# Stacks of q and k filled by 24 copies inside SBUF for each image, in place of three stores to DRAM and twelve loads

## The chip, the cores and the metric

The kernel runs on one core of a Trainium2 chip. The metric is the device time of one launch in microseconds (us); the profile adds a span, from the first to the last instruction of one profiled execution.

## What is computed

One transformer block on four small images. Each image of 112 x 112 pixels is cut into 196 patches of 8 x 8 x 3, which are quantised and embedded as tokens of width 192 (784 tokens in all). Then follow attention with 12 heads of 16 and a mixture of 16 experts of which each token takes two.

```python
h = _L0_tok_ref(x, L0_tok_w, L0_tok_b)                       # quantised patch embedding
h = h + _L0_attn_ref(_layernorm(h), qkv_w, qkv_b, out_w, out_b)
h = h + _L0_ffn_ref(_layernorm(h), Wr, W1, b1, W2, b2)       # 16 experts, top 2

# inside _L0_attn_ref
qkv = (query @ qkv_w.T + qkv_b).reshape(b, n, 3, H, HD)      # H = 12, HD = 16
attn = softmax(einsum('bhqd,bhkd->bhqk', q, k) * HD ** -0.5)
x = einsum('bhqk,bhkd->bhqd', attn, v)
```

## The kernel before

The program for each engine is written out by hand, with semaphores between the engines. One list, made by `schedule()`, holds steps (kind, image, index), and each engine walks this list in order and does its own share of each step. What is behind a waiting instruction on an engine therefore waits too. The image is the unit of the attention part; the kinds of step that matter here are these.

- A1 turns the normalised tokens of an image (TensorE, L1008) and ScalarE copies them to `xnT` (L567). A2 multiplies them with the weights of q and k (TensorE, L1017; three tiles of 128 rows by 196 tokens). A3 does the same for v (L1031), which ScalarE copies to `vaug` (L576).
- q and k are needed more exactly than one bf16 number holds them, so each is split into three bf16 parts (`PARTS` = 3): part 0 is the rounded value, and S1 and S2 subtract a part from the sum in PSUM (TensorE, L1026), after which ScalarE rounds the rest to the next part. The rounding is `take_parts` (L554): two casts a part, one of tiles 0 and 1, one of tile 2. All parts of an image lie in one buffer, `parts`, so part 0 of the next image may be written only when the last image's parts have been taken away.
- B computes the scores with the queries on the partitions, for the maxima (TensorE L1046, VectorE L774), N turns the maxima (L1053, L783, L785), and C computes the scores with the keys on the partitions (L1065, L1068), followed by the exponential on ScalarE (L585) and the product with v (L995). B and C read two stacks, `qst` and `kst` (both in `room`), in which six blocks of 16 rows hold copies of the parts, in the pairing that `STACK` gives. The stacks have three slots, so that image 3 takes the slot of image 0.

In DRAM the tensor `parts_out` stands between `parts` and the stacks. SyncE's queue stores each part (L334, three stores an image) once its two casts are done, and then loads the blocks (L343): six for part 0, four for part 1, two for part 2, each [16, 12, 196], after the store of that part has landed. ScalarE waits at part 0 of image b for the three stores of image b - 1 (L551), and TensorE waits at the first B step of an image for all of its loads (L1038).

The list begins with A1, A2, A3, S1 and S2 of image 0, then the same of image 1, then B of image 0 with those steps of image 2 strewn in. C of image 0 follows with B of image 1, and with A1 (3), A2 (3), S1 (3) and S2 (3) of image 3 after C's indices 1, 3, 5 and 7. The stacks of image 3 are filled at step R, after C of image 0. SyncE's queue also loads the experts' weights in a ring (L323, L327, L328), from the attention part on; these are used from about 148 us.

Of the kernel before, what the change touches and what calls it, by code (L numbers as in the profile page):

```python
# [12 lines left out]
BF16 = mybir.dt.bfloat16  # L13
# [6 lines left out]
P = 128  # L20
IMG = 4
TP = 98
NQ = 2 * TP
NT = 2 * IMG
TOK = NT * TP
D = 192
KC = 96
H, HD = 12, 16
PARTS = 3

STACK = (((0, 1, 2), (3, 4), (5,)), ((0, 3, 5), (1, 4), (2,)))
TILES = 3
XW, YW = 2 * NQ, NQ
LOW = 32
NE, FF = 16, 768
# [67 lines left out]
def vit_block(nc, xp, wtok, tokb, wqkv, wout, wr, w1, w2, b2, consts, out):  # L105
    order = schedule()
# [12 lines left out]
    with ExitStack() as ctx:  # L119
# [3 lines left out]
        def sem(name):  # L123
            return ctx.enter_context(nc.semaphore(name))
# [2 lines left out]
        halves_out = nc.dram_tensor("halves_out", (2 * TOK + (EOG + 1) * CAP, D), F32, kind="Internal").ap()  # L127
        slots = nc.dram_tensor("slots", ((NE + NOV) * CAP, ROW), F32, kind="Internal").ap()


        parts_out = nc.dram_tensor("parts_out", (IMG, PARTS, 2 * D, NQ), BF16, kind="Internal").ap()

        con = sb("con", [P, C_N])
        x_sb = sb("x_sb", [TP, 2 * TOK])
# [103 lines left out]
        var_ready, rstd_ready = sem("var_ready"), sem("rstd_ready")  # L238

        part_ready, rest_ready, stack_in = sem("part_ready"), sem("rest_ready"), sem("stack_in")  # L240
        part_stored = [sem(f"part_stored{p}") for p in range(PARTS)]
        vaug_ready, minus_ready, ltb_ready, copied = (sem(n) for n in ("vaug_ready", "minus_ready", "ltb_ready", "copied"))
        mxp_ready, pick_ready = sem("mxp_ready"), sem("pick_ready")
        s_done, mx_ready = sem("s_done"), sem("mx_ready")
# [65 lines left out]
                        tile(i)  # L310


        @block.sync
        def _(sp):
            sp.dma_start(x_sb[0:KC, :], xp).then_inc(x_in, 16)
# [11 lines left out]
                sp.dma_start(ring2[:, r, :], w2[e]).then_inc(ring_in[r], 16)  # L327
                sp.dma_start(ringb[:, r, :], b2[e:e + 1, :].to_broadcast([P, D])).then_inc(ring_in[r], 16)  # L328

            def store_parts(b):  # L330

                for p in range(PARTS):
                    sp.wait_ge(part_ready, 2 * PARTS * b + 2 * p + 2)
                    sp.dma_start(parts_out[b, p].rearrange("(t p) n -> p t n", p=P),  # L334
                                 parts[:, p, :].rearrange("p (t n) -> p t n", t=TILES)).then_inc(part_stored[p], 16)

            def load_stacks(b):

                for p in range(PARTS):
                    sp.wait_ge(part_stored[p], 16 * (b + 1))  # L340
                    for i, stack in ((0, qst), (1, kst)):
                        for row in STACK[i][p]:
                            sp.dma_start(stack[HD * row:HD * (row + 1), b % 3, :, :],  # L343
                                         parts_out[b, p, D * i:D * (i + 1), :].rearrange("(f h) n -> f h n", h=H)
                                         ).then_inc(stack_in, 16)

            for kind, b, s in order:
                if kind == "S2":
                    store_parts(b)
                if kind == "S2" and b < 3:  # L350
                    load_stacks(b)
                if kind == "R":
                    sp.wait_ge(st_done, H * (b - 2))
                    load_stacks(b)
                if kind == "C" and s % 3 == 1:

                    sp.wait_ge(st_done, H * b + s)
                    if s % 2:
                        load_first(2 * b + s // 6)
                    else:  # L360
                        load_second(2 * b + s // 6)
                if kind == "E1" and b == 0:

                    sp.dma_start(halves_out[0:2 * TOK, :].rearrange("(t p) d -> p t d", p=TP),
                                 padrow[0:TP, 0, 0:D].unsqueeze(1).to_broadcast([TP, 2 * NT, D])
                                 ).then_inc(halves_zeroed, 16)
# [155 lines left out]
        def _(act):  # L522
# [21 lines left out]
            def take_parts(b, p):  # L544

                for i, (at, width) in enumerate(((0, XW), (XW, YW))):
                    if p == 0:
                        computed(act, "A2", b, i)
                        if b:
                            for q in range(PARTS):  # L550
                                act.wait_ge(part_stored[q], 16 * b)  # L551
                    else:
                        act.wait_ge(rest_ready, 2 * (PARTS - 1) * b + 2 * (p - 1) + i + 1)
                    nc.scalar.copy(parts[:, p, at:at + width],  # L554
                                   ps[:, bank_of("A2", b, i), 0:width]).then_inc(part_ready, 1)
                    if p == PARTS - 1:
                        act.wait_ge(part_ready, 2 * PARTS * b + 2 * p + i + 1)
                        act.sem_inc(freed_by("A2", b, i), 1)

            for kind, b, s in order:  # L560
# [6 lines left out]
                    nc.scalar.copy(xnT[0:KC, :, :], pb).then_inc(freed_by(kind, b), 1)  # L567
                if kind in ("A2", "S1", "S2"):
                    take_parts(b, ("A2", "S1", "S2").index(kind))
                if kind == "A3":  # L570
                    computed(act, kind, b)
                    if b == 0:
                        act.wait_ge(pool_set, 4)
                    if b >= 3:
                        act.wait_ge(pv_done, H // GROUP * (b - 2))
                    nc.scalar.copy(vaug[:, b % 3, :, :, 0:HD],  # L576
                                   ps[0:TP, bank_of(kind, b), 0:2 * D].rearrange("p (t h d) -> p t h d", t=2, h=H)
                                   ).then_inc(freed_by(kind, b), 1)
# [366 lines left out]
        def _(pe):  # L945
# [54 lines left out]
            for kind, b, s in order:  # L1000
# [33 lines left out]
                if kind == "B":  # L1034

                    n = H * b + s
                    if s == 0:
                        pe.wait_ge(stack_in, 16 * 12 * (b + 1))  # L1038
                    if n == 0:
                        pe.wait_ge(h_ready, IMG)  # L1040
                    if n >= 2:
# [236 lines left out]
```

## Time and profile before

| what | before |
|---|---|
| median of three runs | 255.24 us (253.79 to 257.86) |
| the profiled execution | 252.97 us |
| its span | 251.1 us |
| TensorE busy | 208.9 us (83%) |
| VectorE busy | 102.6 us (41%) |
| ScalarE busy | 89.4 us (36%) |
| DMA moved | 39.67 MB, mean 158 GB/s |
| mean granted TensorE clock | 0.891 |

PE is TensorE, PEld its weight loads, DVE VectorE, ACT ScalarE, POOL GpSimd and SP SyncE; SPq and ACTq are the instructions by which SyncE and ScalarE issue DMAs. "Idle before" an instruction is the time in which its engine did nothing ahead of it, with what ended that. The granted clock of a stretch is given as a share of TensorE's full speed. The first 148 us are embedding, attention and routing, and the rest is nearly all the experts, in which TensorE is busy almost without a break.

### The profile page before, as it was taken

What the parts mean: (1) busy time and instruction counts of PE and PEld (TensorE: products, weight loads), DVE (VectorE), ACT (ScalarE), POOL (GpSimd) and SP (SyncE); (2) the same over time, 40 slices, a digit from 0 to 9 for tenths busy, and PEclk for the clock granted to TensorE, in tenths of its full rate; (3) what the DMA queues carried; (4) which work ended last, traced back from release to release, by engine and by line L of the source; (5) the groups of instructions that cost most, each with busy time, mean ns of one, the idle gap of its engine ahead of it and who ended that gap; (6) DMA issues with size and microseconds to landing.
All of it is one profiled execution on the core that took longest, in us unless ns stands there. A gap on an engine that the chain in (4) does not pass through costs nothing.

```text
span 251.1 us, 4097 instructions
## 1 busy us (share of the span) xinstructions
PE 208.9 (83%) x1463; PEld 166.0 (66%) x1467; DVE 102.6 (41%) x328; ACT 89.4 (36%) x226; POOL 59.4 (24%) x80
## 2 busy tenths in 40 slices
PE   0398868797988995998869789969999999999940
PEld 0256646673766774565635249968998999999940
DVE  0688126545675673323543105511112143252155
ACT  2233334365453344343213005513534354354400
POOL 6012100000010052042035410373565441122100
PEclk9999999799996597558995599997999999999995
DMA  7993657789778984554001044488898954000063
GB/s 187 298 219 71 133 133 165 141 202 253 169 220 240 328 213 127 147 163 144 0 0 51 26 133 147 124 285 252 242 294 250 272 168 149 16 18 29 22 198 90
DMA packets 26395, 39.67 MB, mean 158 GB/s; under 512 B 8308, under 2 KB 20967, under 8 KB 26375
## 3 DMA queue, kind: packets, MB, share of 16 engines
q1 hardware_dynamic: 20150, 33.46, 48.4%
q10 hardware_dynamic: 3920, 3.15, 5.8%
q0 software_dynamic: 2304, 2.80, 3.6%
q8 instruction: 12, 0.20, 0.3%
q14 instruction: 9, 0.07, 0.1%
HBM read 30.20 MB, written 10.40 MB: 162 GB/s over the span
## 4 chain that ended last, share of the span: by engine, by line
PE 69%; DVE 13%; DMA 6%; issue 4%; SPq 3%; ACT 2%; POOL 1%; another core or an unknown queue 0%; POOLq 0%; ACTq 0%; DVEq 0%
PE ps L1178 17%; PE ps L1192 11%; PE ps L951 7%; PE ps L1065 4%; PE ps L995 4%; PE ps L1046 4%; PE ps L1068 4%; PE ps L1097 3%; PE ps L1017 3%; DVE mx L774 2%; DMA wt_sb<-wtok 2%; SPq L343 2%; PE ps L1111 2%; PE ps L1082 2%; PE ps L1031 2%
## 5 line engine op out<-in xcount | busy, mean ns | idle before, releaser
L630 ACT ACTIVATE room<-ps,ring 128x128 f32<-128x128 f32 x96 | 35.2, 369 | 58.8 <-PE ps L1178 51.7
L1178 PE MATMUL ps<-room,ring 96*128 96x128 f32 x384 | 46.9, 278 | 2.7 <-issue 2.1
L1178 PEld LDWEIGHTS ps<-room,ring 96*128 96x128 f32 x384 | 45.4, 193 | 3.9 <-issue 3.8
L774 DVE TENSOR_REDUCE mx<-ps 98x2 f32<-98x392 f32 x48 | 26.1, 564 | 26.7 <-PE ps L1046 26.2
L1192 PE MATMUL ps<-ring,room 128*128 128x192 f32 x192 | 35.5, 333 | 0.7 <-ACT room L630 0.6
L1192 PEld LDWEIGHTS ps<-ring,room 128*128 128x128 f32 x192 | 31.7, 194 | 1.6 <-ACT room L630 1.1
L481 POOL DMA_INDIRECT halves_out<-room x15 | 14.9, 994 | 49.8 <-DVE room L917 48.3
L951 PE MATMUL ps<-con 128*128 128x512 bf16 x79 | 23.8, 454 | 1.8 <-DVE room L827 1.6
L820 DVE COPY room<-ps 96x256 f32<-96x256 f32 x16 | 6.7, 419 | 43.1 <-PE ps L1139 24.3
L444 POOL TENSOR_TENSOR rstd<-var,power 98x2 f32<-98x2 f32 x8 | 5.6, 706 | 77.9 <-DVE var L699 77.9
L474 POOL DMA_INDIRECT slots<-rows,slotu x16 | 15.7, 982 | 26.7 <-issue 16.6
L1065 PE MATMUL ps<-room 96*98 96x196 bf16 x96 | 19.7, 294 | 2.7 <-DVE mxp L785 2.4
L1046 PE MATMUL ps<-room 96*98 96x196 bf16 x96 | 17.9, 282 | 2.5 <-DMA room<-parts_out 1.7
L1068 PE MATMUL ps<-mxp,pick_room 128*98 128x392 bf16 x48 | 19.1, 398 | 0.0
L1046 PEld LDWEIGHTS ps<-room 96*98 96x98 bf16 x96 | 10.8, 137 | 11.2 <-DVE mx L774 4.5
L585 ACT ACTIVATE x_sb<-ps 98x392 f32<-98x392 f32 x24 | 11.9, 498 | 16.2 <-PE ps L1068 16.0
L951 PEld LDWEIGHTS ps<-con 128*128 128x128 bf16 x83 | 9.2, 114 | 12.6 <-issue 5.8
L1065 PEld LDWEIGHTS ps<-room 96*98 96x98 bf16 x96 | 12.1, 152 | 7.0 <-DVE mxp L785 3.4
L585 ACT ACTIVATE prob_more<-ps 98x392 f32<-98x392 f32 x24 | 12.0, 499 | 13.3 <-PE ps L1068 11.0
L490 POOL DMA_INDIRECT slots<-rows,room x16 | 15.5, 968 | 5.1 <-issue 5.1
L875 DVE TENSOR_TENSOR room<-ps,ringb 128x192 f32<-128x192 f32 x16 | 5.7, 357 | 23.0 <-PE ps L1192 19.9
L554 ACT CAST parts<-ps 128x392 bf16<-128x392 f32 (+1 forms) x24 | 9.2, 408 | 10.7 <-DMA parts_out<-parts 5.1
(165 smaller groups left out, 253.4 us busy)
## 6 DMA issues: line engine op xcount, KB each, us to landing
ring<-w SPq DMA_DIRECT2D x17, 579.0 KB
ring<-w SPq DMA_DIRECT2D x17, 576.0 KB
room<-parts_out SPq DMA_DIRECT2D x48, 73.5 KB, 2.8
parts_out<-parts SPq DMA_DIRECT2D x12, 147.0 KB, 4.4
ringb<-b SPq DMA_DIRECT2D x17, 96.0 KB
slots<-padrow ACTq DMA_DIRECT2D x4, 388.0 KB, 11.4
halves_out<-padrow SPq DMA_DIRECT2D x1, 1176.0 KB
slots<-padrow ACTq DMA_DIRECT2D x1, 1164.0 KB, 15.2
```

Of the source, the lines that this page charges most:

```text
L474: nc.gpsimd.indirect_dma_start(slots, bass.IndirectOffsetOnAxis(slotu[:, b, k, i:i + 1], axis=0), rows[k][:, 2 * b + i, :], None, bounds_c ...
L481: nc.gpsimd.indirect_dma_start(halves_out, bass.IndirectOffsetOnAxis(xs[:, e, ROW - 1:ROW].bitcast(U32), axis=0), eog[:, e % EOG, :], None ...
L490: nc.gpsimd.indirect_dma_start(slots, bass.IndirectOffsetOnAxis(extra_slot[:, k, e:e + 1], axis=0), rows[k][:, e, :], None, bounds_check=( ...
L585: nc.scalar.activation(prob(n), ps[0:TP, 2 + n % 2, 0:2 * NQ].rearrange("p (k n) -> p k n", k=2), ACT.Exp, scale=HD ** -0.5).then_inc(exp_ ...
L630: nc.scalar.activation(hT[:, m, :], ps[:, (FC * e + m) % 4, 0:CAP], ACT.Gelu, bias=ring2[:, e % RING, FC * D + m:FC * D + m + 1]).then_inc ...
L774: V.tensor_reduce(mx[:, i // 6, 2 * (i % 6):2 * (i % 6) + 2], ps[0:TP, n % 2, 0:2 * NQ].rearrange("p (h n) -> p h n", h=2), AX, ALU.max).t ...
L951: mm(ps[:, bank, :], con[:, 0:64].bitcast(BF16), con[:, 0:256].bitcast(BF16), start=True, stop=True)
L1046: last = mm(ps[0:TP, n % 2, NQ * j:NQ * (j + 1)], qst[:, b % 3, hd, TP * qt:TP * (qt + 1)], kst[:, b % 3, hd, :], start=True, stop=True)
L1065: mm(ps[0:TP, 2 + n % 2, NQ * kt:NQ * (kt + 1)], kst[:, b % 3, s, TP * kt:TP * (kt + 1)], qst[:, b % 3, s, :], start=(kt == 0), stop=False ...
L1068: last = mm(ps[0:TP, 2 + n % 2, 0:2 * NQ].rearrange("p (k n) -> p k n", k=2), pick[:, s, :], mxp[:, b % 2, :].unsqueeze(1).to_broadcast([P ...
L1178: last = mm(ps[:, (FC * e + m) % 4, 0:CAP], ring1[:, r, FF * k + P * m:FF * k + P * (m + 1)], xsT[:, side(e), k, :], start=(k == 0), stop= ...
L1192: last = mm(ps[:, 4 + side(e), 0:D], hT[:, m, :], ring2[:, r, D * m:D * (m + 1)], start=(m == 0), stop=(m == FC - 1))
```

## The change

`parts_out`, its stores and its loads are gone. A new function `restack` issues, for each part of each image, DMAs that read `parts` in SBUF and write the stacks in SBUF. To make that possible, the host orders the rows of the q and k weights differently: heads 0 to 7 of q, heads 8 to 11 of q, heads 0 to 3 of k, heads 4 to 11 of k, each group with its 16 features outermost. Such a group lies within one tile of `parts` (at partitions 0 to 127, 0 to 63, 64 to 127 and 0 to 127), and one copy brings it to 16 partitions of a stack. So each block of a stack takes two copies, one of 8 heads and one of 4 heads: 24 an image, 12 for part 0, 8 for part 1 and 4 for part 2.

Image 0's part 1 is issued by ScalarE (`ON_ACT`), after its last casts of that image; all others are issued by SyncE. ScalarE now waits at part 0 of image b for all copies of image b - 1 (`stack_in`), in place of that image's stores, since the copies read `parts` itself. What is computed, the casts, and all that TensorE and VectorE execute are unchanged.

```diff
+PIECES = (((0, 0, 0, 8), (1, 0, 8, 4)), ((1, P // 2, 0, 4), (2, 0, 4, 8)))
 TILES = 3
+RESTACKS = 24
+ON_ACT = 0, 1
...
-        parts_out = nc.dram_tensor("parts_out", (IMG, PARTS, 2 * D, NQ), BF16, kind="Internal").ap()
...
+        def restack(eng, b, p):
+
+            for i, stack in ((0, qst), (1, kst)):
+                for tile, at, head, heads in PIECES[i]:
+                    eng.wait_ge(part_ready, 2 * PARTS * b + 2 * p + 1 + tile // 2)
+                    made = parts[at:at + HD * heads, p, NQ * tile:NQ * (tile + 1)]
+                    for row in STACK[i][p]:
+                        eng.dma_start(stack[HD * row:HD * (row + 1), b % 3, head:head + heads, :], made
+                                      ).then_inc(stack_in, 16)
...
-            def store_parts(b):
+            def load_stacks(b):
 
                 for p in range(PARTS):
-                    sp.wait_ge(part_ready, 2 * PARTS * b + 2 * p + 2)
-                    sp.dma_start(parts_out[b, p].rearrange("(t p) n -> p t n", p=P),
-                                 parts[:, p, :].rearrange("p (t n) -> p t n", t=TILES)).then_inc(part_stored[p], 16)
-
-            def load_stacks(b):
-
-                for p in range(PARTS):
-                    sp.wait_ge(part_stored[p], 16 * (b + 1))
-                    for i, stack in ((0, qst), (1, kst)):
-                        for row in STACK[i][p]:
-                            sp.dma_start(stack[HD * row:HD * (row + 1), b % 3, :, :],
-                                         parts_out[b, p, D * i:D * (i + 1), :].rearrange("(f h) n -> f h n", h=H)
-                                         ).then_inc(stack_in, 16)
+                    if (b, p) != ON_ACT:
+                        restack(sp, b, p)
 
             for kind, b, s in order:
-                if kind == "S2":
-                    store_parts(b)
                 if kind == "S2" and b < 3:
                     load_stacks(b)
...
                         if b:
-                            for q in range(PARTS):
-                                act.wait_ge(part_stored[q], 16 * b)
+                            act.wait_ge(stack_in, 16 * RESTACKS * b)
...
+                if (kind, b) == ("S2", ON_ACT[0]):
+                    restack(act, *ON_ACT)
...
-                        pe.wait_ge(stack_in, 16 * 12 * (b + 1))
+                        pe.wait_ge(stack_in, 16 * RESTACKS * (b + 1))
```

On SyncE's queue, at the place of image 0, there stood these rows (`room` holds the stacks; `part_ready` counts the casts):

```order
L334 DMA parts_out<-parts 128x3x196 [waits part_ready] x3
L343 DMA room<-parts_out 16x2352 [waits part_stored0]
L343 DMA room<-parts_out 16x2352 x5
L343 DMA room<-parts_out 16x2352 [waits part_stored1]
L343 DMA room<-parts_out 16x2352 x3
L343 DMA room<-parts_out 16x2352 [waits part_stored2]
L343 DMA room<-parts_out 16x2352
```

There now stand these, for image 0 without its part 1, and the rows of images 1, 2 and 3 hold part 1 as well:

```order
L321 DMA room<-parts 16x8x196 [waits part_ready]
L321 DMA room<-parts 16x8x196 x2
L321 DMA room<-parts 16x4x196 [waits part_ready]
L321 DMA room<-parts 16x4x196 x2
L321 DMA room<-parts 16x4x196 [waits part_ready]
L321 DMA room<-parts 16x4x196 x2
L321 DMA room<-parts 16x8x196 [waits part_ready]
L321 DMA room<-parts 16x8x196 x2
L321 DMA room<-parts 16x8x196 [waits part_ready]
L321 DMA room<-parts 16x4x196 [waits part_ready] x2
L321 DMA room<-parts 16x8x196 [waits part_ready] x2
```

The second of the two in the last row is image 1's first. SyncE issues 16 DMAs for image 0 where it issued 15, and 24 for each other image where it issued 15, and nothing on this queue waits for a store any more.

On ScalarE, between the last casts of image 0 and part 0 of image 1, there stood these rows:

```order
L554 CAST parts<-ps 128x196 [waits part_ready,rest_ready]
L567 COPY xnT<-ps 96x392 [waits part_ready,misc_ready]
L554 CAST parts<-ps 128x392 [waits part_stored1,part_stored2,part_stored0,misc_ready]
```

There now stand these (L551 and L564 are L554 and L567 of before):

```order
L551 CAST parts<-ps 128x196 [waits part_ready,rest_ready]
L321 DMA room<-parts 16x8x196 [waits part_ready]
L321 DMA room<-parts 16x8x196
L321 DMA room<-parts 16x4x196 [waits part_ready]
L321 DMA room<-parts 16x4x196
L321 DMA room<-parts 16x4x196 [waits part_ready]
L321 DMA room<-parts 16x4x196
L321 DMA room<-parts 16x8x196 [waits part_ready]
L321 DMA room<-parts 16x8x196
L564 COPY xnT<-ps 96x392 [waits part_ready,misc_ready]
L551 CAST parts<-ps 128x392 [waits stack_in,misc_ready]
```

Eight DMA issues have come in ahead of the copy to `xnT` of image 1, and the cast of part 0 waits for `stack_in` where it waited for the three stores.

## Rows read from the trace of the kernel before

**Rows 1.** The page: the span.
```profile
span 251.1 us, 4097 instructions
```

**Rows 2.** The chain that ended last, 20 to 50 us: start us, us, what.
```profile
26.45 0.48 SPq L343
...
32.41 2.91 DMA room<-parts_out
```

**Rows 3.** Timeline, 19 to 50 us: start, us, engine, line, operation, [idle before].
```profile
20.20 2.26 PE L1017 MATMUL ps<-xnT,wqkv_sb 128*128 128x196 f32 x12
21.83 0.49 ACT L554 CAST parts<-ps 128x392 bf16<-128x392 f32 x1 [1.68 <-PE ps L1017]
25.10 0.92 ACT L554 CAST parts<-ps 128x392 bf16<-128x392 f32 x2 [0.21 <-PE ps L1026]
26.20 0.48 ACT L567 COPY xnT<-ps 96x392 f32<-96x392 f32 x1 [0.18 <-ACT parts L554]
26.45 6.38 SPq L343 DMA_DIRECT2D room<-parts_out  x12
26.73 2.26 PE L1017 MATMUL ps<-xnT,wqkv_sb 128*128 128x196 f32 x12 [1.18 <-ACT xnT L567]
29.59 0.71 ACT L554 CAST parts<-ps 128x392 bf16<-128x392 f32 x2 [2.92 <-DMA parts_out<-parts]
32.22 1.46 PE L951 MATMUL ps<-con 128*128 128x512 bf16 x6
35.36 0.37 PE L1046 MATMUL ps<-room 96*98 96x196 bf16 x2 [1.69 <-DMA room<-parts_out]
38.78 0.71 ACT L554 CAST parts<-ps 128x392 bf16<-128x392 f32 x2 [2.18 <-DMA parts_out<-parts]
40.73 0.41 PE L1026 MATMUL ps<-parts,minus 128*128 128x392 bf16 x2
```

**Rows 4.** Timeline, 50 to 80 us, the casts of image 3 and after.
```profile
51.49 0.49 ACT L554 CAST parts<-ps 128x392 bf16<-128x392 f32 x1 [1.03 <-PE ps L1017]
...
52.49 1.01 ACT L585 ACTIVATE prob_more<-ps 98x392 f32<-98x392 f32 x2
...
53.83 0.33 PE L1065 MATMUL ps<-room 96*98 96x196 bf16 x2
...
59.80 0.33 PE L1053 MATMUL ps<-con,mx 98*12 98x98 f32 x2 [0.41 <-DVE mx L774]
...
64.15 6.38 SPq L343 DMA_DIRECT2D room<-parts_out  x12
...
77.58 0.86 PE L1046 MATMUL ps<-room 96*98 96x196 bf16 x4
```

**Rows 5.** Issues at L343, 36 to 43 us: duration ns min/median/max, first and last start; landing.
```profile
L343 SPq DMA_DIRECT2D room<-parts_out x12: 320/420/425, 37.0 to 42.0; - x12
...
DMA to landing us min/median/max: 2.4/2.6/2.8
```

**Rows 6.** The same, 45 to 52 us.
```profile
L343 SPq DMA_DIRECT2D room<-parts_out x12: 319/420/855, 45.6 to 51.1; - x12
...
DMA to landing us min/median/max: 2.8/3.4/3.9
```

**Rows 7.** Timeline, 0.5 to 3.6 us: issues of both queues.
```profile
0.72 0.42 ACTq L523 DMA_DIRECT2D con<-consts  x1
...
1.85 0.60 ACTq L526 DMA_DIRECT2D rowb<-tokb  x1
```

**Rows 8.** Windows: length, busy us by engine (count), granted clock, DMA share, GB/s.
```profile
33.70:35.40 1.70, 0.04 (x1) 0.04 (x1) 0.00 (x0) 0.00 (x0) 0.00 (x0) 1.00 0.96 236
41.00:45.70 4.70, 2.52 (x16) 1.09 (x14) 4.12 (x9) 1.59 (x5) 0.00 (x0) 1.00 0.79 176
45.70:50.00 4.30, 4.28 (x27) 3.91 (x28) 2.09 (x4) 2.01 (x5) 0.00 (x0) 0.60 0.72 123
```

**Rows 9.** The page, DMA issues: count, KB each, median us to landing.
```profile
room<-slots SPq DMA_DIRECT2D x2, 97.0 KB, 2.0
```

More of the change, by code:

```diff
@@ L240, in vit_block @@
         part_ready, rest_ready, stack_in = sem("part_ready"), sem("rest_ready"), sem("stack_in")
-        part_stored = [sem(f"part_stored{p}") for p in range(PARTS)]
         vaug_ready, minus_ready, ltb_ready, copied = (sem(n) for n in ("vaug_ready", "minus_ready", "ltb_ready", "copied"))
@@ L1253 @@
     order = np.arange(3 * D)
-    order[:2 * D] = order[:2 * D].reshape(2, H, HD).transpose(0, 2, 1).reshape(-1)
+    heads = order[:2 * D].reshape(2 * H, HD)
+    order[:2 * D] = np.concatenate([heads[i:j].T.reshape(-1) for i, j in ((0, 8), (8, H), (H, 16), (16, 2 * H))])
     qkv_w, qkv_b = a["L0_attn_qkv_w"][order], a["L0_attn_qkv_b"][order]
```

## The prediction

> **What bounds the kernel now.** I read the chain of waits first, then the timeline of all engines around the fillings of the stacks, the statistics of the DMA issues, and the windows.
>
> The chain runs through SyncE's queue in one place only, from the first load of image 0's stacks to the landing of the last [rows 2]. TensorE waits there for 1.69 us, its one wait for a stack: it is through with everything ahead of B at 33.68 (32.22 + 1.46) and begins B at 35.36 [rows 3]. Twice more the path through DRAM shows on ScalarE: part 0 of image 1 waits 2.92 us and part 0 of image 2 waits 2.18 us for the last image's stores [rows 3]. The second of these costs little, since S1 of image 2 on TensorE (40.73) starts 1.24 us after that part's casts are done (38.78 + 0.71 = 39.49) [rows 3]. At image 3 the casts come right behind TensorE (51.49) and wait for no store [rows 4].
>
> So the time before is not far from what this part would take without any stacks to fill: the ceiling of the gain is the 1.69 us, and a little behind it. After image 3's parts nothing is near: its stacks are loaded from 64.15 to 70.53 and first read at 77.58 [rows 4].
>
> **What the change removes.** Three stores an image and their landing. From the end of part 2's casts of image 0 (25.10 + 0.92 = 26.02) to the landing of the last load (32.41 + 2.91 = 35.32) it took 9.3 us [rows 2, 3]. TensorE, VectorE and the casts keep their work.
>
> **What one copy costs its queue.** Twelve loads in a row started 5.0 us from first to last, so 0.455 us each, of which 0.42 is the issue [rows 5]. Other batches had a slower issue among them: 6.38 us for twelve is 0.53 each, twice [rows 3, 4], and 45.6 to 51.1 is 0.50 each [rows 6]. A copy inside SBUF with 128 short pieces has no row. From below the fastest load issue gives 0.32 + 0.04, from above 0.60 (ScalarE's second issue, beside SyncE's) [rows 5, 7]. ScalarE's first issue took 0.42, like SyncE's [rows 7]. I take 0.48 a copy on either queue, between the clean batch and the mean of the four (0.50).
>
> **What it costs to land.** The loads that wrote the same blocks took 2.4 to 2.8 us from issue [rows 5], 3.4 in the middle of image 2's batch [rows 6], and other loads to SBUF 2.0 [rows 9]. I take 2.4, with 2.0 and 3.4 as ends. The data are no limit: 24 copies move 903 KB (2 x 6 blocks of 16 x 12 x 392 bytes), at 236 GB/s with the DMA engines 96% busy [rows 8] 3.8 us, under the 11.5 us that 24 issues take.
>
> **Image 0.** SyncE can start at 22.35, when the first cast has ended (21.83 + 0.49) [rows 3]. Part 0's twelve copies last until 28.1, part 2's four start by 29.55 and land at 31.95. ScalarE issues its eight from 26.05 (26.02, its casts' end), until 29.9. Its last starts at 29.4 and lands at 31.8. So the stack is full at 32.0, 3.3 us sooner. But the eight issues stand ahead of image 1's `xnT`, whose copy moves from 26.20 to 29.95. From `xnT` to A2 it is 0.53 us, from A2's start to the end of TensorE's work ahead of B 6.95 us (26.73 to 33.68) [rows 3]. A2 begins at 30.5, and B at 37.45, where it began at 35.36: 2.1 us later, though its stack lies ready. Here the cover is gone that before hid `xnT` and A2 of image 1 beneath the stores' wait.
>
> **Image 1.** Part 0's cast needs A2's first tiles (1.63 us after its start, 20.20 to 21.83 [rows 3]) and image 0's copies: 32.1, the two meet. The cast ends at 32.6. Then SyncE issues 24: the last starts 23 x 0.48 = 11.0 us later and lands at 32.6 + 11.0 + 2.4 = 46.05.
>
> **Image 2.** ScalarE's cast of part 0 now waits for all 24 of these copies, to 46.1, where it started at 38.78 [rows 3]. TensorE, whose order is fixed, comes to S1 of image 2 at about 40.73 + 2.1 = 42.8 and stands until 46.65: 3.8 us of waiting, and it is 5.9 us late. B of image 0 with its maxima, N and all of C are behind. The next 24 copies are issued from 46.6 and are in at 46.6 + 11.0 + 2.4 = 60.0.
>
> **Image 3.** Its part 0 waits for them, to 60.1, where it was cast at 51.49 [rows 4]: 8.6 us late. Behind it on ScalarE are its second cast and the exponentials of C's indices 4 and 5. The casts take 0.71 together [rows 3], so the first exponential starts at about 60.9 and ends at 61.4, and TensorE's C index 6, which needs its bank, begins at 61.45 instead of 53.83 [rows 4]. So 7.6 us remain of the 8.6. This is the term that decides. The losses of images 0 to 2 are contained in it and are not added.
>
> **After that** I let the shift stand. The copies of image 3 go out from about 67.4 (59.8 + 7.6: N of image 1 stands right behind C of image 0), the last starts 11 us later and has landed by 81; they are wanted at 77.58 + 7.6 = 85.2 [rows 4]. Nobody waits for `parts` again. The ring's loads behind them move back, but their weights are used from 148 us on.
>
> **The sum.** Span 251.1 + 7.6 = 258.7 [rows 1]. The profiled execution was 1.87 us longer than its span, so its time would be 260.6. The median of the runs before, 255.24, lies 2.3 above the profiled one; against it the forecast is 262.8 us.
>
> **Where a rule and the rows differ.** Each copy holds its queue for 0.42 us and more by the load rows [rows 5], while its data, 903 KB / 24 at 236 GB/s [rows 8], take 0.16. In this case issuing sets the pace. The Trainium skill, in "DMA: Bandwidth & Descriptors", section "Issuing engines are not separate DMA queues", says that issuing from several engines saves only sequencer time, "which is usually small relative to the DMA itself". By that rule the number of copies would not matter, and the first rival below would be the outcome.
>
> **The rivals.**
> *Not slower: only the data and the landing count.* If a copy held its queue for no longer than its data take, 0.16 us, image 0's stack would be full at about 29, and the next two images' 24 copies (3.8 + 2.4 us after the first cast) before their successors need `parts`. Only the removed wait would be left, for 251.1 - 1.7 = 249.4, or 253.5 against the median. For it: the shorter path. Against it: no load issue in 48 took under 0.32. It decides from a pitch of 0.31 down: 23 pitches and 2.4 + 0.5 of landing and cast, twice after 32, then end at the old 52.1. For image 0 alone it needs 0.22, since eight of ScalarE's issues must end by 27.8. Chance 5%.
>
> *Within 2%: cheap issues and landings.* With 0.36 and 2.0, `parts` comes free for image 2 at about 41.9 and for image 3 at 52.7. C index 6 is nearly on time, and B's 1.1 us of delay remains: 252.2, or 256.3. Values between this and mine, and any slack of the later stages that I miss, lie here too. Chance 17%.
>
> *Slower still: the two queues hinder each other, and landings are long.* With 0.60 a copy at image 0, 0.53 after it and 3.4 to land, image 0's stack is in at 34.8, image 1's at 50.9, image 2's at 66.5, and C index 6 is 14 us late: 265, or 269 against the median. For it: ScalarE's 0.60 [rows 7] and the 3.4 of image 2's loads [rows 6]. Chance 13%.
>
> *The clock.* After a stretch in which TensorE was busy 2.52 of 4.70 us, the granted clock was 0.60 over the next 4.30 us [rows 8], between its levels of 1.2 and 2.4 GHz. The new waits are longer (3.8 us at image 2, and another before S1 of image 3). A low clock between them is hidden by the wait for image 2's copies; one after 61 us adds 1 to 3 us. It widens each case and is none by itself.
>
> **How the numbers follow.** My forecast (+5 to +10 us) has 65%, the rivals 5, 17 and 13. The time is 262.8. A range of 258 to 268 leaves out about 12% below, at the cheap end, and 8% above, at the dear one; it holds my case and the nearer parts of its neighbours. A change under 2% (5.1 us) is about what a measurement of this kernel cannot tell from none. Slower by over 2% is my forecast and the dear rival, 78%. Within 2% are the cheap case and 2 points of the first rival, 19%. The other 3 points are faster by over 2%: the ceiling of 1.7 us alone doesn't reach that, only together with a higher clock in the middle.
>
> **What would show it.** In the profile after: copies on SyncE's queue at about 0.48 us each, 24 in 11 to 12 us; B of image 0 starting near 37.4; S1 of image 2 near 46.6 behind a wait of ScalarE for DMA; the cast of image 3's part 0 near 60; from there all rows about 7.6 us later. The prediction is wrong if the issues come closer than 0.36 us, if the landing is far from 2.4, if ScalarE's wait at image 2 is short, or if later stages give the time back.

## The result and the profile after

The change made the kernel slower. The ratio of the times, after to before, is 1.085 with a 95% interval of 1.077 to 1.093. The medians of ten runs each are 277.72 us after and 258.69 before. Runs over 1.5% above the fastest of their kernel are left out of the ratio, and the others average 276.1 and 254.5. So 21.6 us were lost where 7.6 were forecast, and the range, up to 268, didn't hold the time.

| what (starts in us) | before | after |
|---|---|---|
| span of the profiled execution | 251.1 us | 276.5 us |
| span of a second profiled execution | 253.2 us | 273.8 us |
| one issue of a load or copy, median | 0.42 us | 0.595 us |
| B of image 0 starts | 35.36 | 41.65 |
| cast of part 0 of image 2 | 38.78 | 53.21 |
| cast of part 0 of image 3 | 51.49 | 71.32 |
| N of image 1 | 59.80 | 80.88 |

The page of the kernel after, its span, busy times and the group of ScalarE's casts, which answer to [rows 1]:

```profile
span 276.5 us, 4127 instructions
...
PE 218.0 (79%) x1463; PEld 173.5 (63%) x1467; DVE 102.6 (37%) x328; ACT 89.0 (32%) x226; POOL 59.4 (21%) x80
...
L551 ACT CAST parts<-ps 128x392 bf16<-128x392 f32 (+1 forms) x24 | 9.2, 410 | 24.7 <-DMA room<-parts 20.9
```

The page of the kernel before has the same group so:

```profile
L554 ACT CAST parts<-ps 128x392 bf16<-128x392 f32 (+1 forms) x24 | 9.2, 408 | 10.7 <-DMA parts_out<-parts 5.1
```

TensorE executes the same 1463 matmuls. What is new is 20.9 us in which ScalarE's casts waited for DMA, where they waited 5.1 before.

The timeline of the kernel after, 19 to 60 and 59 to 84 us (start, us, engine, line, operation, idle before), which answers to [rows 3, 4]. The first row ends where its view does. The row at 72.48 is C's index 6 of image 0, at 53.83 before:

```profile
22.31 37.70 SPq L321 DMA_DIRECT2D room<-parts  x50
...
26.10 5.24 ACTq L321 DMA_DIRECT2D room<-parts  x8
31.45 0.48 ACT L564 COPY xnT<-ps 96x392 f32<-96x392 f32 x1 [5.45 <-issue]
31.98 4.29 PE L1016 MATMUL ps<-xnT,wqkv_sb 128*128 128x196 f32 x12 [6.46 <-ACT xnT L564]
35.71 0.91 ACT L551 CAST parts<-ps 128x392 bf16<-128x392 f32 x2 [3.79 <-DMA room<-parts]
...
41.65 0.34 PE L1045 MATMUL ps<-room 96*98 96x196 bf16 x2
...
53.21 0.71 ACT L551 CAST parts<-ps 128x392 bf16<-128x392 f32 x2 [10.37 <-DMA room<-parts]
53.75 0.67 PE L1025 MATMUL ps<-parts,minus 128*128 128x392 bf16 x2 [6.61 <-ACT parts L551]
...
71.32 0.71 ACT L551 CAST parts<-ps 128x392 bf16<-128x392 f32 x2 [6.72 <-DMA room<-parts]
71.86 0.57 PE L1025 MATMUL ps<-parts,minus 128*128 128x392 bf16 x2 [3.38 <-ACT parts L551]
...
72.48 0.56 PE L1064 MATMUL ps<-room 96*98 96x196 bf16 x2
...
80.88 0.33 PE L1052 MATMUL ps<-con,mx 98*12 98x98 f32 x2 [0.41 <-DVE mx L773]
```

The row at 31.45 shows ScalarE's eight issues ahead of image 1's tokens. The three casts of part 0 stand 17.5 and 18.1 us apart. From 22.3 to 69.6 SyncE's queue issues all 64 copies of images 0 to 2, with only two real pauses. It stops for 3.3 us behind image 0's and for 2.3 us behind image 1's, until the last copy has landed and the next cast is done. N of image 1 is 21.1 us late (80.88 for 59.80), so nearly all of the 21.6 us is lost ahead of it. The issues of the kernel after, 20 to 35 us and 34 to 50 us, answer to [rows 5]:

```profile
L321 SPq DMA_DIRECT2D room<-parts x16: 592/602/752, 22.3 to 32.3; - x16
L321 ACTq DMA_DIRECT2D room<-parts x8: 605/614/705, 26.1 to 30.7; - x8
...
DMA to landing us min/median/max: 2.0/2.3/3.3
...
L321 SPq DMA_DIRECT2D room<-parts x22: 547/596/601, 36.2 to 49.6; - x22
...
DMA to landing us min/median/max: 1.9/2.1/2.3
```

22 issues started 13.4 us from first to last: 0.64 each. In the median landing is as short as expected.

### The profile page after: what moved, and what is told of

Its sections match the earlier page's. It is cut to its first block, busy times and chain, and to the rows that moved or that the text cites. A ratio compares the mean times of both kernels' runs of the same rounds, so it can differ in the third digit from the quotient of the medians.

```text
span 276.5 us, 4127 instructions
## 1 busy us (share of the span) xinstructions
PE 218.0 (79%) x1463; PEld 173.5 (63%) x1467; DVE 102.6 (37%) x328; ACT 89.0 (32%) x226; POOL 59.4 (21%) x80
## 4 chain that ended last, share of the span: by engine, by line
PE 58%; DVE 10%; SPq 9%; DMA 7%; issue 6%; ACT 3%; POOL 3%; ACTq 2%; another core or an unknown queue 1%; POOLq 0%; DVEq 0%
PE ps L1177 17%; PE ps L1191 10%; SPq L321 8%; PE ps L994 4%; PE ps L950 4%; PE ps L1064 4%; PE ps L1067 3%; PE ps L1045 3%; PE ps L1016 2%; DMA wt_sb<-wtok 2%; POOL slots L472 2%; PE ps L1030 2%; PE ps L1096 2%; ACTq L321 2%; DMA room<-parts 2%
## 5 line engine op out<-in xcount | busy, mean ns | idle before, releaser
L1177 PE MATMUL ps<-room,ring 96*128 96x128 f32 x384 | 48.8, 286 | 2.5 <-ACT room L629 1.5
L1177 PEld LDWEIGHTS ps<-room,ring 96*128 96x128 f32 x384 | 47.6, 201 | 3.5 <-issue 1.9
L1191 PE MATMUL ps<-ring,room 128*128 128x192 f32 x192 | 36.1, 334 | 1.6 <-ACT room L629 1.4
L1064 PE MATMUL ps<-room 96*98 96x196 bf16 x96 | 21.0, 310 | 2.4 <-DVE mxp L784 2.3
L950 PE MATMUL ps<-con 128*128 128x512 bf16 x79 | 21.3, 415 | 1.8 <-DVE room L826 1.6
L1067 PE MATMUL ps<-mxp,pick_room 128*98 128x392 bf16 x48 | 20.8, 433 | 0.0
L1045 PE MATMUL ps<-room 96*98 96x196 bf16 x96 | 20.1, 313 | 0.3 <-DVE mx L773 0.2
L1045 PEld LDWEIGHTS ps<-room 96*98 96x98 bf16 x96 | 12.6, 157 | 10.0 <-issue 4.6
L1064 PEld LDWEIGHTS ps<-room 96*98 96x98 bf16 x96 | 12.9, 160 | 6.8 <-DVE mxp L784 3.5
L551 ACT CAST parts<-ps 128x392 bf16<-128x392 f32 (+1 forms) x24 | 9.2, 410 | 24.7 <-DMA room<-parts 20.9
L1016 PE MATMUL ps<-xnT,wqkv_sb 128*128 128x196 f32 x48 | 11.5, 401 | 6.6 <-ACT xnT L564 6.5
L950 PEld LDWEIGHTS ps<-con 128*128 128x128 bf16 x83 | 8.5, 105 | 10.5 <-issue 2.2
```

The source lines that it names most:

```text
L950: mm(ps[:, bank, :], con[:, 0:64].bitcast(BF16), con[:, 0:256].bitcast(BF16), start=True, stop=True)
L1016: last = mm(ps[:, bank_of(kind, b, i), NQ * n:NQ * (n + 1)], wqkv_sb[:, k, P * tile:P * (tile + 1)], xnT[:, k, :], start=(n == 0 and k == ...
L1045: last = mm(ps[0:TP, n % 2, NQ * j:NQ * (j + 1)], qst[:, b % 3, hd, TP * qt:TP * (qt + 1)], kst[:, b % 3, hd, :], start=True, stop=True)
L1064: mm(ps[0:TP, 2 + n % 2, NQ * kt:NQ * (kt + 1)], kst[:, b % 3, s, TP * kt:TP * (kt + 1)], qst[:, b % 3, s, :], start=(kt == 0), stop=False ...
L1067: last = mm(ps[0:TP, 2 + n % 2, 0:2 * NQ].rearrange("p (k n) -> p k n", k=2), pick[:, s, :], mxp[:, b % 2, :].unsqueeze(1).to_broadcast([P ...
L1177: last = mm(ps[:, (FC * e + m) % 4, 0:CAP], ring1[:, r, FF * k + P * m:FF * k + P * (m + 1)], xsT[:, side(e), k, :], start=(k == 0), stop= ...
```

## Experiments

Every ratio below is to the kernel before, run beside it on the same chip, and behind it stands its 95% interval. The experiments ran in three batches, each with its own runs of the kernel before, so ratios of different batches compare less well than the rows of the traces. The theory: time goes by issues in a row on one queue, and the late freeing of `parts` hands each image's loss to the next. The rivals: the issues alone matter (no hand-over), the transfers themselves are slow, or TensorE's clock.

**What one issue costs (p_issue).** This kernel does none of the block's work. `s` is in SBUF, `src` and `room` are in DRAM, `d` are destinations in SBUF; eight DMAs of a form, then a wait for all.

```diff
+series(sp, 0, lambda t: sp.dma_start(d[0][blk(t), :, :], src[16 * t:16 * t + 16, 0:8 * N]))   # L43
+series(sp, 1, lambda t: sp.dma_start(d[1][blk(t), :, :], s[:, 0:N]))                          # L44: a copy of 8 heads
+series(sp, 2, lambda t: sp.dma_start(d[2][blk(t), 0:4, :], s[0:64, 0:N]))                     # L45: a copy of 4 heads
+series(sp, 3, lambda t: sp.dma_start(d[3][blk(t), :, :], s[0:16, 0:8 * N]))                   # L46
+series(sp, 4, lambda t: sp.dma_start(d[4][:, t, :], s[:, 0:N]))                               # L47
+series(sp, 5, lambda t: sp.dma_start(d[5][blk(t), :, :], src[:, 0:N]))                        # L48
...
+series(sp, 12, lambda t: sp.dma_start(room[t], s[:, 0:N]))                                    # L53
+series(sp, 7, lambda t: sp.dma_start(d[7][blk(t), 0:4, :], src[16 * t:16 * t + 16, 0:4 * N])) # L54
```

L49 and L51 read 16 rows of 8 separate pieces of 196 (from DRAM and from SBUF); L55 (SyncE) and L65 (ScalarE) are L44 on both queues at once, L68 is L44 on ScalarE's queue alone.

> This kernel does none of the block's work: it only issues series of eight DMAs of one form, each series after the last one has landed, and writes zeros. In the kernel after, a copy held its queue for 0.595 us (pitch 0.64) where a load of the kernel before held it for 0.42. Theory A, the two sides are cut differently (128 rows of 196 against 16 x 8 x 196): about 0.60 for that form from SBUF and from DRAM alike, 0.42 for 128x196 to 128x196, for 16x1568 to 16x1568 inside SBUF and for 16x8x196 to 16x8x196. Theory B, a source in SBUF costs more whatever its form: 0.60 for each copy inside SBUF, 0.42 for each load from DRAM. Theory C, the number of pieces: 0.60 for each form with 128 pieces, 0.42 for 16 pieces, and between them for 64. Theory D, both queues at once slow each other: 0.42 on one queue alone, 0.60 only in the series in which ScalarE issues beside SyncE. Landing: 2.0 to 2.3 us for copies inside SBUF, as in the kernel after.

The issues of p_issue by line: duration in ns (min/median/max), first and last start.

```profile
L43 SPq DMA_DIRECT2D d<-src x8: 396/420/420, 3.5 to 6.7; - x8
...
L44 SPq DMA_DIRECT2D d<-s x8: 590/598/672, 8.6 to 13.2; - x8
...
L45 SPq DMA_DIRECT2D d<-s x8: 547/594/596, 15.4 to 19.8; - x8
...
L46 SPq DMA_DIRECT2D d<-s x8: 572/589/591, 21.8 to 26.2; - x8
...
L47 SPq DMA_DIRECT2D d<-s x8: 518/602/612, 28.4 to 32.8; - x8
...
L48 SPq DMA_DIRECT2D d<-src x8: 598/599/647, 34.7 to 39.3; - x8
...
L49 SPq DMA_DIRECT2D d<-src x8: 560/598/600, 41.8 to 46.3; - x8
...
L53 SPq DMA_DIRECT2D room<-s x8: 358/432/432, 55.5 to 58.8; - x8
...
L54 SPq DMA_DIRECT2D d<-src x8: 319/422/422, 60.7 to 64.2; - x8
...
L55 SPq DMA_DIRECT2D d<-s x8: 598/600/611, 66.0 to 70.5; - x8
DMA to landing us min/median/max: 2.5/4.2/4.8
L65 ACTq DMA_DIRECT2D d<-s x8: 584/624/841, 66.1 to 70.8; - x8
```

In the medians there are two prices on SyncE's queue and none between. 0.42 to 0.43 us: transfers with DRAM on one side whose rows lie in one run each, as many on one side as on the other. 0.59 to 0.60: every copy from SBUF to SBUF, also that of 16 long rows to 16 long rows (L46) and that of equal shapes (L47), and a load from DRAM of 128 short rows into 16 long ones (L48) or of 16 rows of separate pieces (L49). So theories A and B each hold in part, and a copy that has both properties pays once (L44). Theory C falls: L46 moves 16 pieces at 0.589 and L53 moves 128 at 0.432. Theory D falls for the issue (0.598 and 0.600), but not for the landing, which rises from 2.2 to 4.2 us when both queues issue.

**The late freeing alone (b_war).** The kernel before; only ScalarE's wait is the new one.

```diff
-                            for q in range(PARTS):
-                                act.wait_ge(part_stored[q], 16 * b)
+                            act.wait_ge(stack_in, 16 * LOADS * b)      # LOADS = 12
```

> The kernel before, in which ScalarE waits at part 0 for the last image's twelve loads and not for its three stores, as it waits for the copies in the kernel after. Stores, loads and their number are unchanged. My theory, that freeing parts late is what carries the loss from image to image: part 0 of image 1 cast at 35.4 instead of 29.6, that of image 2 at about 48 instead of 38.8, that of image 3 at about 61 instead of 51.5, and 8 us longer than before in all. Rival, the loss comes from the dearer and more numerous issues alone and the wait only shows them: within 2 us of the kernel before.

Ratio 1.027 (0.999 to 1.054). The timeline of b_war, 25 to 70 us:

```profile
35.41 0.71 ACT L554 CAST parts<-ps 128x392 bf16<-128x392 f32 x2 [8.51 <-DMA room<-parts_out]
...
46.48 0.71 ACT L554 CAST parts<-ps 128x392 bf16<-128x392 f32 x2 [5.45 <-DMA room<-parts_out]
...
59.27 0.48 ACT L554 CAST parts<-ps 128x392 bf16<-128x392 f32 x1 [1.64 <-PE ps L1017]
...
67.58 0.33 PE L1053 MATMUL ps<-con,mx 98*12 98x98 f32 x2 [0.42 <-DVE mx L774]
```

The first cast is where it was expected, the second 1.5 us sooner, and image 3's waits for TensorE alone. N of image 1 is 7.8 us late (59.80 before). The interval of the time holds 1, so the time alone doesn't rule the rival out. The trace does: ScalarE waits 8.51 and 5.45 us for the loads, and the delay behind it is 7.8 us even with twelve cheap loads.

**The same with 24 cheap loads (b_split_war).** The stores stay, and each load is cut in two. Number and wait are those of the kernel after, the price is a load's.

```diff
+                            for head, heads in ((0, 8), (8, 4)):
+                                made = parts_out[b, p, D * i:D * (i + 1), :].rearrange("(f h) n -> f h n", h=H)
+                                sp.dma_start(stack[HD * row:HD * (row + 1), b % 3, head:head + heads, :],
+                                             made[:, head:head + heads, :]).then_inc(stack_in, 16)
```

> The kernel before with each of its loads cut in two (8 heads and 4 heads, 24 loads an image) and with ScalarE's wait at part 0 for all loads of the last image. The stores stay. It has the number of issues and the wait of the kernel after at the price of a load, 0.46 apiece. My theory: image 0's last load lands at 35.4 + 12 x 0.46 = 40.9 instead of 35.4, each round takes 11.1 + 5.5 = 16.6 us, so the cast of image 3's part 0 starts near 74 instead of 51.5 and it is 20 to 23 us longer than the kernel before. Rival, doubling the loads costs little since the stores' landing covers their issue: within 3 us of the kernel with the late wait alone (b_war).

Ratio 1.084 (1.070 to 1.098), as slow as the kernel after. The timeline of b_split_war, 20 to 80 us:

```profile
40.43 0.71 ACT L555 CAST parts<-ps 128x392 bf16<-128x392 f32 x2 [13.30 <-DMA room<-parts_out]
...
43.95 11.14 SPq L346 DMA_DIRECT2D room<-parts_out  x24
56.54 0.71 ACT L555 CAST parts<-ps 128x392 bf16<-128x392 f32 x2 [10.04 <-DMA room<-parts_out]
...
73.93 0.71 ACT L555 CAST parts<-ps 128x392 bf16<-128x392 f32 x2 [6.61 <-DMA room<-parts_out]
```

The theory said 40.9 and about 74. One load holds its place in the row for 0.46 us (11.14 / 24). The bytes are those of b_war, so twelve more issues an image account for the 14.7 us from 59.27 to 73.93. For three images they are 16.6 us (3 x 12 x 0.46, an estimate), so little is hidden, and the rival falls.

**A second buffer for the parts (e_dbl).** The kernel after, with the parts of images 1 and 3 in a ring slot that is loaded later, and a semaphore for each image.

```diff
-                        if b:
-                            act.wait_ge(stack_in, 16 * RESTACKS * b)
-                    nc.scalar.copy(parts[:, p, at:at + width],
+                        if b >= 2:
+                            act.wait_ge(stack_in[b - 2], 16 * RESTACKS)
+                    nc.scalar.copy(half[b % 2][:, p, at:at + width],
```

> The kernel after with a second buffer for the parts, used for images 1 and 3, so that ScalarE waits at part 0 of image b for the copies of image b - 2. The copies, their number and their queues are unchanged. My theory: no wait of ScalarE at part 0 of images 1 to 3, B of image 0 at about 40, B of image 1 bound by its stack at about 52, C's index 6 of image 0 at about 60.5 instead of 72.5 in the kernel after, and 6 to 8 us longer than the kernel before in all, so 12 to 15 us shorter than the kernel after. Rival, the queue's 64 issues in a row alone are the bound: the stack of image 2 arrives no earlier than 66 in either, and it stays within 4 us of the kernel after.

Ratio 1.053 (1.049 to 1.058). No cast waits for DMA, and N of image 1 comes at 67.37, 7.6 us late, as the theory had it. The interval lies below that of the kernel after, so the rival falls. But the time is 13 us over the kernel before, not 6 to 8. The timeline of e_dbl, 71 to 92 us, shows the rest:

```profile
71.77 15.93 SPq L324 DMA_DIRECT2D room<-ring  x24
...
89.39 0.89 PE L1048 MATMUL ps<-room 96*98 96x196 bf16 x4 [3.35 <-DMA room<-ring]
```

Image 3's 24 copies start behind the ring's loads and now end after TensorE needs them: 3.35 us of waiting that I hadn't priced. B of image 2 waits for its copies too, 0.48 us. The three make 11.4 us, and where the rest of the 13 lies is not shown.

**All copies on SyncE (e_allsp).** `ON_ACT` is turned off.

```diff
-ON_ACT = 0, 1
+ON_ACT = -1, 1
```

> The kernel after with image 0's part 1 issued by SyncE too, so that ScalarE issues no copies. My theory: image 1's normalised tokens are copied at 26.2 and A2 starts at 26.7, but image 0's last copy is in only at 22.3 + 23 x 0.64 + 2.3 = 39.3 instead of 35.6, and since all that follows hangs on the copies of one image after the other, the whole is 3 to 4 us longer than the kernel after. Rival, ScalarE's eight issues ahead of image 1's tokens and the low clock behind them are what costs: as fast as the kernel after or up to 3 us faster.

Ratio 1.118 (1.109 to 1.127), 3.3 points above the kernel after. Its casts of part 0 start at 40.25, 57.77 and 76.34, against 35.71, 53.21 and 71.32, so the profile puts the loss at 4.5 to 5 us, where 3 to 4 were expected. Image 1's A2 runs at full clock here (2.26 us from 26.75), and it doesn't help: the next wait is for the copies. The rival falls.

**Part 1 on GpSimd's queue (e_pool).** The same 24 copies, 16 on SyncE and 8 on GpSimd.

```diff
-                    if (b, p) != ON_ACT:
+                    if p != 1:
                         restack(sp, b, p)
+                if kind == "S2" and b < 3:
+                    restack(pool, b, 1)      # and the same at R, for image 3
```

> The kernel after with part 1 of every image (8 of its 24 copies) issued by GpSimd, which is idle in this stretch, instead of SyncE and ScalarE. The same 24 copies. My theory, that time goes by issues in a row on one queue, times 0.64, and is carried by the late freeing of the parts: the rounds of copies last 0.5 + 15 x 0.64 + 2.3 = 12.4 us instead of 17.8, so the cast of image 3's part 0 starts near 60.5 instead of 71.3, and the whole is 8 to 10 us longer than the kernel before, where the kernel after was 21. Rival, the copies as transfers are slow (small pieces, all engines, 4.2 to 4.4 us to land where two queues issue): rounds as long as in the kernel after, within 3 us of its time.

Ratio 1.033 (1.023 to 1.044). The timeline of e_pool, 20 to 80 us:

```profile
37.42 4.12 POOL L322 DMA_DIRECT2D room<-parts  x8 [6.87 <-ACT parts L558]
...
48.05 0.71 ACT L558 CAST parts<-ps 128x392 bf16<-128x392 f32 x2 [6.61 <-DMA room<-parts]
...
60.45 0.73 ACT L558 CAST parts<-ps 128x392 bf16<-128x392 f32 x2 [1.98 <-DMA room<-parts]
```

A round takes 12.4 us, from 48.05 to 60.45, exactly the 0.5 + 15 x 0.64 + 2.3 of the theory. N of image 1 comes at 67.80, 8.0 us late. The bytes and pieces are those of the kernel after, so slow transfers are out. As a time the ratio is 6 to 11 us, which is too wide to test the expected 8 to 10 more closely.

**Both (e_dbl_pool).** e_dbl and e_pool together.

> Both: a second buffer for the parts, and part 1 of every image issued by GpSimd. My theory: no cast waits for copies, the stack of image 0 is full at about 35, B of image 0 starts at about 35 as in the kernel before, B of image 1 finds its stack at 46 as before, nothing is left of the loss, and the time is within 1% of the kernel before. Rival, the copies as transfers are slow: 5 us or more above it.

Ratio 1.011 (1.003 to 1.019). No cast and no matmul waits for a copy, and N of image 0 starts at 44.50 (44.56 before). The two causes together hold all of the loss but about 1%. What that 1% is was not settled.

**The clock (e_awake).** The kernel after, with twelve filler matmuls ahead of the wait at image 3, whose results nobody reads. A second line, not shown, has them written to an unused bank.

```diff
-         "S2", 1): 6,
+         "S2", 1): 6, ("A2", 3): 12,
```

> The kernel after with twelve filler matmuls into an unused bank behind A2 of image 3, while TensorE would wait for the casts of image 3. Their results are read by nobody. Theory, the clock: TensorE's wait of 3.4 us before S1 of image 3 is gone, the granted clock stays near 1.00 over the next 6 us instead of 0.50, N of image 1 comes near 78.2 instead of 80.9, and the whole is 2 to 4 us shorter than the kernel after. Rival, the low clock there is hidden by ScalarE's and VectorE's work: no difference.

Ratio 1.073 (1.066 to 1.080), which overlaps with that of the kernel after. The windows of e_awake (length, busy by engine, granted clock, DMA share, GB/s):

```profile
64.00:71.50 7.50, 6.55 (x45) 4.33 (x44) 2.00 (x4) 0.50 (x1) 0.00 (x0) 1.00 0.27 60
72.00:78.00 6.00, 5.79 (x43) 3.57 (x43) 1.73 (x4) 4.48 (x13) 0.00 (x0) 0.72 0.92 289
```

The same stretch of the kernel after:

```profile
72.00:78.00 6.00, 5.95 (x34) 3.67 (x37) 1.70 (x3) 4.05 (x12) 0.00 (x0) 0.50 0.88 275
```

The timeline of e_awake, 64 to 82 us, C's index 6 of image 0 and N of image 1:

```profile
72.69 0.37 PE L1064 MATMUL ps<-room 96*98 96x196 bf16 x2
...
79.79 0.33 PE L1052 MATMUL ps<-con,mx 98*12 98x98 f32 x2 [0.41 <-DVE mx L773]
```

TensorE still waited 1.47 us, and the clock fell less. From C's index 6 to N of image 1 it took 7.10 us here, and 8.40 and 7.93 in the two profiles of the kernel after. At a granted clock of 1.00 it took 5.97 before (53.83 to 59.80) and 5.96 in e_pool. So the low clock behind the third wait costs 2.0 to 2.4 us, and the fillers won 0.8 to 1.3 of them. That the whole becomes 2 to 4 us shorter is not shown.

**Run-to-run differences (b_again, a_again).** Both kernels, unchanged, profiled once more.

> The kernel before, profiled once more. Between N of image 1 and N of image 2 TensorE works through the same instructions in every kernel here, but it took 16.0 us at a granted clock of 1.00 in the kernel before and 19.0 at 0.82 in the kernel after. If that is the change's doing, it takes 16.0 here again; if the clock there differs from run to run, it can take 19 here, and these 3 us are no term of the change.

> The kernel after, profiled once more, with the same question: 19.0 us between N of image 1 and N of image 2 if the change causes it, and 16 or 19 by chance if not. The casts of part 0 should start at 35.7, 53.2 and 71.3 again, within 0.5.

The kernel after, again, timeline from 36 to 97 us:

```profile
71.85 0.71 ACT L551 CAST parts<-ps 128x392 bf16<-128x392 f32 x2 [6.97 <-DMA room<-parts]
...
80.94 0.33 PE L1052 MATMUL ps<-con,mx 98*12 98x98 f32 x2 [0.41 <-DVE mx L773]
96.89 0.33 PE L1052 MATMUL ps<-con,mx 98*12 98x98 f32 x2 [1.27 <-DVE mx L773]
```

From N of image 1 to N of image 2 it is 15.95 us here and was 19.05 in its first profile; the kernel before took 15.95 both times, but with the fillers of the next experiment 18.91. The same instructions run there at a granted clock of 1.00 or 0.82. Those 3 us come and go within one kernel, so they are not counted as a term of the change. In b_again image 1's A2 took 3.94 us instead of 2.26, with no harm to the casts of image 2 (38.86).

**A version to beat both (e_best, b_fill).** Four fillers behind A1 of image 1, in e_dbl_pool and in the kernel before.

```diff
-AWAKE = {("A1", 0): 2,
+AWAKE = {("A1", 0): 2, ("A1", 1): 4,
```

> The kernel with both (a second buffer for the parts, part 1 of every image issued by GpSimd) and four filler matmuls behind A1 of image 1, where TensorE waits about 1.2 us for ScalarE. In the profile of the same without fillers A2 of image 1 ran at a low clock, 3.78 us instead of 2.26. If the clock there falls for want of work: A2 takes 2.26 us and the time is about 1 us under the kernel before, 0.99 to 1.00. If it falls for another reason, or the 1.5 us are hidden: 1.01, as without fillers.

> The kernel before with the same four fillers alone. Its profile shows A2 of image 1 at full clock already and its B bound by the loads' landing, so no difference, within 0.5%. If the fillers help e_best and not this one, the change of the copies has a use of its own, up to the 1.69 us that TensorE waits for the loads.

Ratios 1.015 (1.009 to 1.021) and 1.005 (0.999 to 1.010). A2 of image 1 took 2.26 us in both. For e_best 0.99 to 1.00 had been expected with that, and it did not come. A2 of image 2 ran low there instead, at 3.94 us, and B of image 0 started at 35.77 behind a wait of 2.01 us for the copies, where it started at 35.36 before. So even on two queues the 24 copies fill image 0's stack no sooner than the old path, and the 1.69 us are not collected. Neither kernel beats the one before.

## Why the prediction was right or wrong

**Right: the direction and the mechanism.** It named the three links and the order in which they bite: ScalarE's eight issues ahead of image 1's tokens, the casts of part 0 waiting for the last image's copies, and SyncE's 24 issues in a row. The casts and S1 wait in the trace where it said. b_war and e_pool gave the size of the wait and of a round.

**Wrong: the price of one issue.** "I take 0.48 a copy on either queue" is the step that failed. It measured 0.64 (0.595 and a gap). The forecast for the cast of image 3's part 0 was 60.1, and 71.3 was measured. The 61 pitches that lie on the path (15 at image 0, 23 each at images 1 and 2) make 61 x 0.16 = 9.8 us of these 11.2. The rest is landing at image 0 (next) and one issue of 1.19 us at image 2. The upper end of 0.60 was in the text, from ScalarE's second issue, but as the effect of two queues at once, so it was applied to image 0 only. p_issue shows that one queue alone pays it, for the form of the transfer. The text had even said that a copy inside SBUF had no row; the range should have carried 0.60 and its gap for all of them, which by the forecast's own steps puts the cast at 69.6 and the time above the range.

**Landing.** 2.4 us was taken and 2.1 to 2.3 measured in the median. For image 0 the last took up to 3.3, with both queues issuing: 0.9 us more than forecast.

**The cover that went.** B of image 0 was to start at 37.45 and started at 41.65. The tokens were 1.5 us later (31.45 for 29.95), and behind a wait of 6.46 us A2 ran at the low clock: 4.29 us where 2.26 had been taken. This was absorbed, since the casts waited for copies anyway; e_allsp, where it is gone, is slower still.

**What is given back.** I let 1.0 us of the 8.6 come back behind the wait at image 3, and 1.2 did: the delay was 19.8 us at that cast and 18.65 at C's index 6. But then it grew to 21.1 at N of image 1, as the clock was 0.50 over 6 us of this stretch. The text had 1 to 3 us for this as a widening of each case and nothing in the sum; 2.0 to 2.4 were added in fact.

**The stacks of image 3.** Their slack was put at 4 us. The copies were issued from 80.50 to 96.9 and B of image 3 began at 101.46 without a wait for them, so the slack held; e_dbl, where the shift is smaller, shows that it was close.

**The rivals.** "Only the data and the landing count" is refuted by p_issue, and by b_split_war, whose twelve more issues an image of the same bytes cost 14.7 us. A copy kept its queue for 0.64 us, and its data take 0.11 to 0.21 us at the 236 GB/s of [rows 8] (an estimate). The Trainium skill ("DMA: Bandwidth & Descriptors", section "Issuing engines are not separate DMA queues") says that the sequencer's time is usually small relative to the DMA itself. For these transfers of 25 to 50 KB that does not hold. The dear rival had the right direction, at 269 us, with the wrong reason: the queues do not hinder each other's issues (0.598 alone, 0.600 beside ScalarE's). There is also a slip of 0.5 us in it, as by its own terms image 2's stack is in at 67.0. With 0.64 for every copy and its landing of 3.4 its steps put the cast of image 3 at 72.6, where 71.3 was measured.

## What to carry to other kernels

Count DMA issues in a row on one queue and multiply by the time that an issue of that very form holds the queue; a form without a row in the trace is a reason to measure it or to widen the range to the dearest issue seen. When a copy replaces a store and a load, ask how long its source stays occupied: the store freed the buffer after one landing, the 24 copies after the last of them, and everything ordered behind the next write waits. A path through DRAM with few, plain and cheap transfers can be faster than a direct one with many.

## What the runs showed of the hardware that was not expected

- In the medians of p_issue's series a DMA issue held SyncE's queue for 0.42 to 0.43 us or for 0.59 to 0.60, with nothing between, by the form and not by the bytes or pieces: SBUF to SBUF always 0.59 to 0.60. On ScalarE's queue the same copy took 0.62.
- In e_pool GpSimd's queue issued eight copies in 4.12 us, 0.52 each, which is less than SyncE's 0.64 for the same form.
- In p_issue two queues slowed each other's transfers without slowing their issues. With both issuing copies to the same 16 partitions at a time, landing rose from 2.2 to 4.2 us, and the DMA engines moved 103 GB/s at a busy share of 0.84. The same copies on SyncE's queue alone moved 79 GB/s at 0.36. For a full busy share that is 123 against 219 GB/s (estimates), and [rows 8] with 236 GB/s at 0.96 give 246. In the kernel after, where both queues issued from 26 to 31 us but to different rows of the stacks, it was 96 GB/s at 0.41, or 234. So on one queue the short pieces and the 16 partitions cost little, and what made the two queues of p_issue slow was not tried. The Trainium skill ("DMA: Bandwidth & Descriptors", section "Why small descriptors are slow (HBM only)") says that transfers from SBUF to SBUF don't suffer from small descriptors. The series on one queue, of 392-byte pieces, agrees with it. The windows of p_issue (POOL is the only engine listed), then one of the kernel after:

```profile
10.00:15.00 5.00, 0.00 (x0) 1.00 0.36 79
...
66.00:72.00 6.00, 0.00 (x0) 1.00 0.84 103
```

```profile
26.00:32.00 6.00, 0.02 (x1) 0.02 (x1) 0.41 (x2) 0.48 (x1) 0.00 (x0) 0.64 0.41 96
```
